# Graph kernel on one core: zero rows in the count stage, setup tables by part, the layers' scale from row maxima, layer norm shared out

**Profiler page.** How to read it: one execution, slowest core, us unless ns; L and a number is a source line. 1 busy time by engine, 2 the same in 40 slices (tenths; PEclk the granted TensorE clock), 3 DMA queues, 4 the chain that set the end, 5 groups by cost and what they waited for, 6 DMA issues and landing times.

```text
span 1748.5 us, 24965 instructions
## 1 busy us (share of the span) xinstructions
PE 1348.3 (77%) x6709; PEld 839.3 (48%) x6709; DVE 1284.9 (73%) x3825; ACT 755.1 (43%) x1388; POOL 819.6 (47%) x655
## 2 busy tenths in 40 slices
PE   3656666689898956799999999999722577778593
PEld 3333333345454556476776676777622322222352
DVE  8899999711423164588899889988578999996635
ACT  0488888244343520133333333333101488889110
POOL 5132232000000007888888888888553378888001
PEclk9989888798999975699999999999556589999696
DMA  1111111133332104444444444444312000000001
GB/s 37 39 46 46 47 44 42 57 108 116 108 105 70 63 14 103 98 114 121 122 116 118 122 122 115 119 122 121 98 56 82 0 1 1 1 0 1 3 1 28
DMA packets 103788, 119.06 MB, mean 68 GB/s; under 512 B 54124, under 2 KB 95909, under 8 KB 103710
## 3 DMA queue, kind: packets, MB, share of 16 engines
q1 hardware_dynamic: 70366, 87.98, 16.0%
q0 software_dynamic: 33344, 30.15, 8.1%
HBM read 66.11 MB, written 51.49 MB: 67 GB/s over the span
## 4 chain that ended last, share of the span: by engine, by line
DVE 43%; PE 20%; DMA 14%; issue 9%; POOL 6%; ACT 3%; SPq 2%; DVEq 1%; POOLq 0%; ACTq 0%
PE PS L1298 10%; DVE arena L667 8%; DMA arena<-src_part,counts_T 7%; DVE arena L666 6%; POOL arena L545 5%; DVE PS L1081 5%; DVE arena L1102 4%; DMA running_sums<-arena 4%; DVE arena L943 3%; DVE arena L919 2%; PE PS L1336 2%; DVE arena L929 2%; DMA dst_part_at_first_edge<-zeros 2%; PE PS L1287 1%; POOL dst_part_at_first_edge L528 1%
## 5 line engine op out<-in xcount | busy, mean ns | idle before, releaser
L545 POOL DMA_INDIRECT arena<-src_part,counts_T x345 | 439.4, 1274 | 105.2 <-issue 72.9
L574 POOL TENSOR_TENSOR arena<-arena 125x500 f32<-125x500 f32 (+1 forms) x175 | 196.1, 1152 | 92.0 <-ACT arena L1712 91.0
L1246 PE MATMUL PS<-arena 125*125 125x500 f16 x588 | 165.1, 440 | 90.7 <-DVE arena L667 79.5
L1298 PE MATMUL PS<-counts_T,arena 125*96 125x500 f16 (+1 forms) x1050 | 217.7, 364 | 7.7 <-DVE arena L764 7.7
L1525 PE MATMUL PS<-arena 125*97 125x500 f32 (+1 forms) x350 | 176.9, 607 | 41.8 <-DVE arena L1102 34.3
L667 DVE TENSOR_SCALAR arena<-arena 125x500 f16<-125x500 int16 x588 | 203.6, 346 | 0.0
L528 POOL DMA_INDIRECT dst_part_at_first_edge<-arena,row_of x25 | 31.9, 1277 | 343.9 <-DVE arena L864 336.5
L1298 PEld LDWEIGHTS PS<-counts_T,arena 125*96 125x96 f16 x1050 | 120.3, 126 | 108.6 <-issue 37.2
L1246 PEld LDWEIGHTS PS<-arena 125*125 125x125 bf16 x588 | 91.4, 158 | 164.8 <-issue 138.5
L1454 PE MATMUL PS<-arena,counts_T 125*96 125x500 f16 x380 | 152.3, 401 | 17.3 <-DVE arena L919 17.2
L1682 ACT ACTIVATE arena<-arena 125x480 f32<-125x480 f32 x85 | 51.3, 604 | 264.1 <-DVE arena L967 264.0
(11 more groups left out here) (336 smaller groups left out, 2590.6 us busy)
## 6 DMA issues: line engine op xcount, KB each, us to landing
dst_part_at_first_edge<-zeros SPq DMA_DIRECT2D x120, 166.0 KB
arena<-dst_part_at_first_edge SPq DMA_DIRECT2D x85, 234.4 KB
running_sums<-arena SPq DMA_DIRECT2D x85, 234.4 KB
arena<-src_part,counts_T POOLq DMA_INDIRECT x345
counts_T<-src_last_steps SPq DMA_DIRECT2D x21, 244.1 KB
lent_counts<-counts_T SPq DMA_DIRECT2D x6, 762.9 KB
counts_T<-lent_counts SPq DMA_DIRECT2D x6, 762.9 KB
X<-x SPq DMA_DIRECT2D x2, 1171.9 KB
```

Of the source, the lines that this page charges most:

```text
L545: pool.indirect_dma_start(out=Z[:, slot, k, :], out_offset=None, in_=P_dram, in_offset=bass.IndirectOffsetOnAxis(ap=src_idx[:, i * G + k:i ...
L574: pool.tensor_tensor(v, v, dst_rows[:, k % 2, 0, 0:nn], ALU.add).then_inc(att_added, 1)
L1246: pe.matmul(PS[0:P, bass.ds(regs[j], B * W)], onehotL[:, hot(s), :], onehotR[hot(s)], start=False, stop=True, skip_group_check=True).then_ ...
L1298: last = pe.matmul(PS[0:D, 512 * (k % 2):512 * (k % 2) + nn], SPL[:, s, b, :] if isinstance(b, int) else SPL[:, s, bass.ds(b, 1), :].rearr ...
```

**Timings so far.**

| what | value |
|---|---|
| profiled execution, its own time | 1750.35 us |
| its span | 1748.5 us |
| TensorE matmul busy | 1348.3 us (77%) |
| VectorE busy | 1284.9 us (73%) |
| GpSimd busy | 819.6 us (47%) |
| ScalarE busy | 755.1 us (43%) |
| setup, to the first one-hot | 0 to 59.4 us |
| count stage, to its last one-hot | 59.4 to 313.1 us |
| graph layers, to the last sum | 313 to 625 us |
| layer norm ahead of the second block, to its last group | 626.6 to 649.3 us |

**Computes.**

```python
edge_index = jnp.stack([src, dst])
h = jnp.maximum(_layernorm(x, axis=-1), 0.0)
x = x + _L0_gnn_ref(h, edge_index, ...)     # three graph convolutions
h = jnp.maximum(_layernorm(x, axis=-1), 0.0)
x = x + _L1_gnn_ref(h, edge_index, edge_attr_4, ...)  # edge messages, batch norms
h = jnp.maximum(_layernorm(x, axis=-1), 0.0)
x = x + _L2_gnn_ref(h, ...)                 # attention
h = jnp.maximum(_layernorm(x, axis=-1), 0.0)
x = x + _L3_gnn_ref(h, ...)                 # mean of neighbours

# _L0_gnn_ref
def gcn_conv(h, W, b):
    hw = h @ W.T
    msg = norm * hw[row]                    # norm = dinv[row] * dinv[col]
    out = jax.ops.segment_sum(msg, col, num_segments=N)
    return out + b
h = jax.nn.relu(x @ W_in.T + b_in)
for l in range(N_LAYERS):
    h = h + jax.nn.relu(gcn_conv(h, gcn_W[l], gcn_b[l]))
return h @ W_out.T + b_out
```

**Change tried.** Six parts. (1) The zero rows, 24 groups of five tiles: twelve groups go out in the count stage, one each time ten more strips have been copied out, the other twelve with attribute groups 8 to 19. (2) The two comparisons `below` move from GpSimd to VectorE, and TensorE takes each of the five parts of the setup tables when it is made. (3) The clearing of the banks comes ahead of the step counts. (4) The scale of a graph layer comes from the maxima of each node's row, multiplied by `dinv`, in place of the maximum of the scaled rows; the last two ranges are scaled after that maximum has gone to TensorE. (5) ScalarE does the relu of the first product. (6) In the layer norm GpSimd subtracts the mean and ScalarE squares.

```diff
@@ -50,6 +50,7 @@
 LENT_AT = {1: (0, 1, 2), 4: (3,), 6: (4,), 8: (5,)}
 ZW = 340
 ZERO_GROUPS = T * D // ZW // 5
+ZERO_EARLY = ZERO_GROUPS // 2
 EDGE_PRODUCTS = 2 * NG + 3 * (len(PB) + 1)
 LN_EPS = 1e-5
 BN_EPS = 1e-5
@@ -217,7 +218,7 @@
         SPB = AR[0:P, 2400:4800].bitcast(fp16).rearrange("p (b c) -> p b c", c=2 * D)
         take = carver(AR[:, 4800:6000])
         top_spread = take(P, P)
-        maxima = take(P, len(PB))
+        row_top = take(P, B)
         top, half_scale, unscale = take(P, 1), take(P, 1), take(P, 1)
         dinv_unscaled = take(P, B)
         spare = take(P, 2 * 500)
@@ -265,6 +266,7 @@
         zeros_set = sem("zeros_set")
         nf_stored, nf_back = sem("nf_stored"), sem("nf_back")
         sums_here = [sem(f"sums_here{g}") for g in range(NG)]
+        means_known, means_off, off_squares = sem("means_known"), sem("means_off"), sem("off_squares")
         block_sums, node_sum, msg_scale, shifted, x_dev, x_dev_sq = (
             sem("block_sums"), sem("node_sum"), sem("msg_scale"), sem("shifted"), sem("x_dev"), sem("x_dev_sq"))
         ct_done, ct_stored, ct_back = sem("ct_done"), sem("ct_stored"), sem("ct_back")
@@ -374,7 +376,17 @@
             for dram, tile in ((edge_cols, ecols[:, 0:2]), (weights_msg_edge, W3[:, 0:D])):
                 sp.dma_start(tile, dram).then_inc(ld_e, 16)
 
+            def zero_rows(group):
+
+                for t in range(5):
+                    reach(sp, d_zero[t], 16 * group)
+                    w0 = (5 * group + t) * ZW
+                    sp.dma_start(F_dram.rearrange("(p j) c -> p (j c)", p=P)[:, w0:w0 + ZW], zeros[:, :]).then_inc(d_zero[t], 16)
+
             sp.wait_ge(zeros_set, 1)
+            for group in range(ZERO_EARLY):
+                sp.wait_ge(window_out, 20 + 10 * group)
+                zero_rows(group)
             sp.wait_ge(attr_ones, 1)
             for i, (e0, tiles, n) in enumerate(STAT_GROUPS):
                 if i >= 2:
@@ -389,11 +401,8 @@
                 if i == 3:
                     sp.wait_ge(hT_psum, NG)
                     sp.dma_start(X[:, :, :], x.rearrange("(b p) c -> p b c", p=P)).then_inc(ld_x, 16)
-                if 0 <= i - 2 < ZERO_GROUPS:
-                    for t in range(5):
-                        reach(sp, d_zero[t], 16 * (i - 2))
-                        w0 = (5 * (i - 2) + t) * ZW
-                        sp.dma_start(F_dram.rearrange("(p j) c -> p (j c)", p=P)[:, w0:w0 + ZW], zeros[:, :]).then_inc(d_zero[t], 16)
+                if 0 <= i - 8 < ZERO_GROUPS - ZERO_EARLY:
+                    zero_rows(ZERO_EARLY + i - 8)
 
             sp.wait_ge(layer_done, 1)
             for k in range(3):
@@ -494,9 +503,6 @@
             pool.wait_ge(pool_consts, 7)
             pool.tensor_copy(identb[:, :], ident[:, :]).then_inc(pool_consts, 1)
             pool.memset(onehotR[0], 0.0).then_inc(hots_zero, 1)
-            pool.wait_ge(ld_edges, 48)
-            pool.tensor_scalar(below[:, 0, 0:N], iota_n[:, 0:N], run_last, None, ALU.is_ge).then_inc(runs_below, 1)
-            pool.tensor_scalar(below[:, 1, 0:N], iota_n[:, 0:N], run_last, None, ALU.is_gt).then_inc(runs_below, 1)
             pool.wait_ge(runs_below_sum, 1)
             pool.iota(iota_w, pattern=[[1, B * W]], base=0, channel_multiplier=0).then_inc(win_iota, 1)
             pool.wait_ge(run_rows_known, 1)
@@ -518,6 +524,11 @@
             pool.wait_ge(window_out, NWIN)
             pool.wait_ge(var_ready, 1)
             pool.memset(TB[D:D + 1, :], 1.0).then_inc(tb_ones, 1)
+
+            for g in range(NG):
+                bl = slice(G * g, G * g + G)
+                pool.wait_ge(means_known, g + 1)
+                pool.tensor_tensor(H[:, bl, :], X[:, bl, :], lnm[:, bl].unsqueeze(2).to_broadcast([P, G, D]), ALU.add).then_inc(means_off, 1)
 
             pool.wait_ge(last_idx, 1)
             for k in range(5):
@@ -609,6 +620,8 @@
             dve.tensor_tensor(r_v, r_w0, r_o, ALU.subtract).then_inc(step_rows, 1)
 
             dve.wait_ge(ld_edges, 48)
+            dve.tensor_scalar(below[:, 0, 0:N], iota_n[:, 0:N], run_last, None, ALU.is_ge).then_inc(runs_below, 1)
+            dve.tensor_scalar(below[:, 1, 0:N], iota_n[:, 0:N], run_last, None, ALU.is_gt).then_inc(runs_below, 1)
             floor_div(f_q, e_src, P)
             link(dve.tensor_scalar(f_r, f_q, -float(P), None, ALU.mult))
             q3 = lambda k: tq[:, k, :, :].rearrange("p c i -> p (c i)")
@@ -624,11 +637,9 @@
             for c in range(RC):
                 link(dve.tensor_scalar(tq[:, 3, c, :], ones[0:RR, :], cols[:, 2, c:c + 1], None, ALU.mult))
                 link(dve.tensor_scalar(sel_a, iota_s[0:RR, :], cols[:, 0, c:c + 1], None, ALU.is_ge))
-                ins = dve.scalar_tensor_tensor(sel[:, c, :], iota_s[0:RR, :], cols[:, 1, c:c + 1], sel_a, ALU.is_lt, ALU.mult)
-                if c == RC - 1:
-                    ins.then_inc(tile_tables, 1)
-                else:
-                    link(ins)
+                dve.scalar_tensor_tensor(sel[:, c, :], iota_s[0:RR, :], cols[:, 1, c:c + 1], sel_a, ALU.is_lt, ALU.mult
+                                         ).then_inc(tile_tables, 1)
+                dve.wait_ge(tile_tables, c + 1)
 
             dve.wait_ge(runs_below_sum, 1)
             link(dve.tensor_scalar(upto_pos[:, :, :], PS[0:P, 3584:3584 + 2 * B].rearrange("p (q b) -> p q b", q=2), float(P - 1), None, ALU.min))
@@ -731,25 +742,32 @@
                 n0, nn = PB[k]
                 return slice(n0 // P, (n0 + nn) // P), nn // P
 
+            def peaks(k):
+
+                bl, nb = blocks_of(k)
+                link(dve.tensor_reduce(row_top[:, bl], H[:, bl, :], AX.X, ALU.max))
+
             def scaled(k):
 
                 bl, nb = blocks_of(k)
                 link(dve.tensor_tensor(TMP[k], H[:, bl, :], over_blocks(dinv[:, bl], nb), ALU.mult))
-                link(dve.tensor_reduce(maxima[:, k:k + 1], TMP[k].rearrange("p b c -> p (b c)"), AX.X, ALU.max))
+
+            LATE = len(PB) - 2
 
             def find_scale():
 
-                link(dve.tensor_reduce(top, maxima, AX.X, ALU.max))
-                dve.tensor_scalar(top_spread, ones[:, :], top, None, ALU.mult).then_inc(top_ready, 1)
+                link(dve.tensor_tensor(row_top, row_top, dinv[:, :], ALU.mult))
+                link(dve.tensor_reduce(top, row_top, AX.X, ALU.max))
+                dve.tensor_scalar(top_spread, ones[:, :], top, 1.0e-30, ALU.mult, ALU.max).then_inc(top_ready, 1)
+                for k in range(LATE, len(PB)):
+                    scaled(k)
                 dve.wait_ge(prod_psum, n_prod[0] + 1)
                 dve.tensor_reduce(top, POA[n_prod[0] % 2][0:P, 0, 0:P], AX.X, ALU.max).then_inc(prod_used, 1)
                 n_prod[0] += 1
                 dve.wait_ge(prod_used, n_prod[0])
-                link(dve.tensor_scalar(top, top, 1.0e-30, None, ALU.max))
                 link(dve.tensor_scalar(top.bitcast(i32), top.bitcast(i32), EXPONENT, None, ALU.bitwise_and))
                 link(dve.tensor_scalar(unscale, top, 2.0 ** -14, None, ALU.mult))
                 link(dve.reciprocal(half_scale, unscale))
-                link(dve.tensor_scalar(dinv_unscaled, dinv[:, :], unscale, None, ALU.mult))
 
             n_split = [0]
 
@@ -776,15 +794,17 @@
 
             rsqrt(dinv[:, :])
 
-            def to_h(bl, ps, g):
-                dve.tensor_scalar(H[:, bl, :], ps, 0.0, None, ALU.max).then_inc(prod_used, 1)
-            products(to_h)
+            n_prod[0] += NG
+            for k in range(len(PB)):
+                dve.wait_ge(prod_used, -(-blocks_of(k)[0].stop // G))
+                peaks(k)
+                if k < LATE:
+                    scaled(k)
             dve.wait_ge(ld_p, 16 * 4)
-            for k in range(len(PB)):
-                scaled(k)
             for l in range(3):
                 find_scale()
                 split(half_scale, True)
+                link(dve.tensor_scalar(dinv_unscaled, dinv[:, :], unscale, None, ALU.mult))
                 if l == 1:
 
                     dve.wait_ge(ld_x, 32)
@@ -822,8 +844,17 @@
             def to_x(bl, ps, g):
                 dve.tensor_tensor(X[:, bl, :], ps, X[:, bl, :], ALU.add).then_inc(prod_used, 1)
                 dve.wait_ge(prod_used, n_prod[0] + 1)
-                deviations(bl, G)
+                link(dve.tensor_reduce(lnm[:, bl], X[:, bl, :], AX.X, ALU.add))
+                dve.tensor_scalar(lnm[:, bl], lnm[:, bl], -1.0 / D, None, ALU.mult).then_inc(means_known, 1)
+                if g:
+                    deviations_summed(g - 1)
+
+            def deviations_summed(g):
+                bl = slice(G * g, G * g + G)
+                dve.wait_ge(off_squares, g + 1)
+                link(dve.tensor_reduce(lnv[:, bl], Y[:, bl, :], AX.X, ALU.add))
             products(to_x)
+            deviations_summed(NG - 1)
             dve.engine_nop().then_inc(layer_done, 1)
 
             dve.wait_ge(edge_const_psum, 1)
@@ -1211,25 +1242,25 @@
                 for b in range(B):
```

(32 more changed lines are left out.)

**Forecast.** It took the changed stages to run one after the other, so savings add, with VectorE pacing the count stage: 17 + 1.5 - 2 + 12.5 + 5 + 2 + 3 = 39 us off 1748.4, giving 1709 us, range 1697 to 1722.

**Outcome.** The edit cost 1.4% of the run time.

The changed kernel took 1777.11 us (median of four runs, 1774.96 to 1778.89), the kernel before 1750.65 us beside it. The ratio is 1.0145, 95% interval 1.0119 to 1.0172: slower by 1.5%, where 1709 us was forecast. The profiled execution took 1774.96 us, with a span of 1773.1 us.

A forecast was written before the change was run, and what follows sets the result against it.

The forecast's parts named there:

- 2 us for the zero rows in the count stage: Count stage: half the zero rows pass beside gathers requested nearly 10 us ahead, six banks give slack; 2 us lost.
- The way named for a slower kernel: Count stage: twelve zero-row bursts each delay a gather about 14 us, 55 us of stall in all, 1764 us; slower 0.03.
- Forecast 18.5 us: Setup: 17 us from comparisons on VectorE and table products run meanwhile, plus 1.5 us for clearing banks before step counts.
- 3.5 us for both: Setup: the two comparisons moved to VectorE cost about 3.5 us together, against 8.21 us each on GpSimd.
- 12.5 us for layer 1 without zero rows: Layer 1: no 8.4 us wait for edge attributes, and no 1.5 us charges for sums at a lower clock; saves 12.5 us.
- 5 for its start by an earlier scale: Before layer 1: ScalarE's relu, maxima beside the products and two late blocks save about 5 of TensorE's 8.93 us wait.
- 1 for each later layer: Graph layers after layer 1: each saves 1 us.
- 3 us of 6.6 possible: Layer norm: subtraction and square off VectorE for five groups save 6.6 us at most; waits for other engines leave 3.

**Why the prediction was wrong.**

**The main cause.** Half of the zero rows were moved into the count stage, and there they stop TensorE. Each burst of five tiles reads SBUF for about 9 us; TensorE takes the PSUM positions of each twelve products from a table in SBUF into registers, and most loads that meet a burst end only about when the burst does, after up to 10.22 us, where no load of the kernel before took over 3.67. The 49 loads took 60.6 us more in all. TensorE issues no product meanwhile, VectorE runs out of free one-hot tiles, and it stood idle for 58.4 us, nearly all at the twelve bursts (9.3 us more, at the start of the stage, belong to the setup below). With the zero rows put back behind the attribute groups, and all else kept, the kernel took 1726.34 us instead of 1777.11. With the bursts left where they were, but copied from a zero tile in DRAM, it took 1710.22, and no load took over 3.66 us. With fourteen products to a load (1820.06 us, one execution) the stops moved to each fourteenth product. That the loads stop is shown by their rows; that the SBUF reads of the zero rows stop them is shown by the copy from DRAM.

**The step that failed.** The prediction charged 2 us for the zero rows in the count stage. It looked at one neighbour of the new traffic only, the gathers of run rows, and was right there: their median time to landing went from 4.9 to 5.2 us. It did not ask what else reads SBUF on its own account in that stage, nor how much time TensorE had to spare. The stage grew by 71.7 us instead, 58.4 of them the pauses just named. The trace of before had the sign, the row of these loads (how many, then the shortest, the median and the longest in ns):

```profile
L1237 PEldq TENSOR_LOAD <-arena x49: 1575/3568/3670, 58.0 to 310.5; - x49
```

They take 149.7 us together, in a stage of 253.8 us, and from the second dozen on the next load starts about 2.1 us after the last has ended, the time to issue twelve products. That is 5.2 us a dozen, all of the time in which VectorE makes twelve pairs. No product behind the first dozen waited for its one-hots, which had been ready for at least 0.87 us. So TensorE had next to no room, and the fifteen one-hot tiles were all that lay between a stop of 9 us and VectorE.

**The way named for a slower kernel.** The forecast gave, as its strongest rival, bursts that delay a gather by 14 us each, 55 us of stalls in all and 1764 us for the kernel. The size of the stalls was near by chance (58.4 us), for the road was another: ScalarE waited for a gather once, for 15.4 us, and that was the first gather, ahead of any zero row.

**The setup.** Forecast 18.5 us, found 20.4: the comparisons cost 1.02 us each on VectorE, where 3.5 us for both had been scaled from a one-hot's 0.34 us for 500 columns (which would give 4.25), and the tables follow. But half of it was given back, for which the forecast had no term. GpSimd's first gather used to start in a pause of VectorE; now the one-hots start first, and it takes 19.1 us instead of 1.4. VectorE lost 9 to 11 us for that. When it waited for the first two gathers to be issued, the kernel with the zero rows put back went from 1726.34 to 1716.09 us.

**The graph layers.** Forecast 12.5 us for layer 1 without zero rows (TensorE would no longer wait for edge attributes queued behind them), 5 for its start by an earlier scale, 1 for each later layer; measured 14.3 (of which about 1 is the scale), 5.0, 1.0 and 1.5. With the zero rows put back, layer 1 took 105.3 us again, against 90.4. This part was right.

**The layer norm.** Moving the subtraction and the square off VectorE was to save 3 us of 6.6 possible; the stage got 6.5 shorter. GpSimd's subtraction took 0.99 us and ScalarE's square 0.60, and VectorE hardly waited for them, since it does the next group's sums meanwhile.

**The sum without the fault.** With the same bursts read from DRAM the kernel took 1710.22 us, and 1709 had been forecast. That is luck: layer norm, setup and layer 1 saved some 8 us more than forecast and the part behind the layer norm, which the forecast left alone, became 4.5 us shorter, while the count stage became 10.8 us longer instead of 2, mostly for the first gather. These nearly cancel.

**What to carry to other kernels.**

Before moving transfers into a quiet stage, list everything in it that reads or writes memory outside the engines' operands, register loads of tables, counts and addresses above all, and see from their rows how long each takes and how much room it leaves; idle DMA engines say nothing about that, and an engine's share of busy time does not count such loads. Where a constant has to be spread over DRAM beside such loads, copy it from DRAM: here that was worth 67 us against the same copy from SBUF. And when a stage is made to start earlier, look at what used to happen in the pause before it: a GpSimd gather that had 1.4 us of quiet can take 19 once VectorE streams.

**What the runs showed of the hardware that was not expected.**

A load of 15 registers from SBUF by TensorE's sequencer took 3.57 us, and 1.58 in every fourth case, as long as no transfer read SBUF; beside bursts of zero rows from SBUF it took 4.05 to 10.22 us in thirteen cases, and in two more, both of the short kind, 1.84 and 3.65. Beside transfers of the same length that read DRAM it took at most 3.66 us. ScalarE's loads of 8 strip counts behaved alike: a median of 1.77 us, and 3.9 to 6.3 us in the four cases that met a burst longest. The gathers of run rows, which GpSimd issues and which write SBUF, stopped no load: in the kernel before packets of a gather passed during 44 of the 49 loads, and none took over 3.67 us. Not tried: whether reads of other partitions do the same.

The short loads are those of groups 0, 4, 8 and so on, in every kernel with twelve products to a load. Rows of the table are 15 words of 4 bytes, so these are the rows that begin a multiple of 16 bytes behind the table's start; with rows of 21 words again every fourth load was short, 1.61 us against 4.97. If that is the reason, rows padded to 16 words would save some 2 us in three loads of four, an estimate from these figures that no run tried.

The Trainium skill, "SBUF — State Buffer", section "SBUF: two separate sides", says that engine ports and the ports of the DMA side are disjoint and cannot slow each other. That cannot be carried over to an engine's loads of registers from SBUF: there this case differs, and the 1777.11 against 1710.22 us decide; whether the operands of products are slowed no run here separates.

GpSimd's first gather, started 0.4 us after VectorE's stream of one-hots, took 19.1 us in four kernels and ended about 1.3 us after VectorE paused; with fourteen products a load it took 13.2 us and ended without a pause, where two one-hots took 0.53 and 0.50 us instead of 0.24 and 0.33. Started before the stream, it took 1.43 us. All later gathers took 1.2 to 1.6 us in the midst of the same stream. The same page of the Trainium skill, section "Who interferes with whom", says that VectorE in its two-port modes contends with GpSimd for a shared port pair, and that GpSimd then lacks port time to write descriptors. That fits the first gather; which mode the one-hots ran in, and why the later gathers do not suffer, no run here shows.
